# A Hadamard layer's gated product in seven block products, and context keys transposed in another place

### Which function is being tuned?

```python
def _L0_attn_ref(x, w_qkv, w_swiglu, w_out):
    ...
    uv = y @ w_swiglu.T
    ...
def _L0_ffn_ref(input, SU_ug, SU_dp, Wscale_ug, Wscale_dp, W_up, W_gate, W_down):
    ...
    x = fwht(x * SU_ug) / SCALE
    x_up = x @ W_up.T * (Wscale_ug[:INTER] * SCALE)
    x_gate = x @ W_gate.T * (Wscale_ug[INTER:] * SCALE)
    ...
    x = fwht(x * SU_dp) / SCALE
    x = x @ W_down.T * (Wscale_dp * SCALE)
```

### What was edited?

Layer one's attention part has five pairs in the old form and eleven in seven products, where it had four and twelve. The Hadamard layer has two pairs in the old form and fourteen in seven products, with its butterfly levels beside them, two levels beside each of the first three. The sum of two weight blocks overwrites one of them in place, so that three buffers per pair do in place of four; the scales of the Hadamard layer go into its SiLU and its last products. Scratch for that layer lies in the place of the transposed context keys (KT), so the transposes of the keys move from layer one's attention part to the Hadamard layer's output projection.

```diff
-        self.sevens(c, 4, self.weights4(c.pre, "glu", 0), c.XN, ...
+        self.sevens(c, range(5, 16), c.XN, ...
...
+        self.sevens(c, range(2, 16), c.XH, [TS[0], TS[1], c.XH[:, 0:2, hs(1)], TS[2]],
+                    lambda f: [kt(2400, 256), kt(2656, 256), self.small[:, 432:688]] if f % 2 else
+                    [self.ar(26240 + 256 * i, 256) for i in range(3)], lambda f: self.small[:, 32:32 + H2],
+                    lambda f: c.H[:, 15, hs(1)] if f < 15 else self.ar(26240, H2))
+        c.o = self.residual(c, ("o", 2), ..., lambda h: [("glu", "gated", 2, 14, h), ("level", 3, 3)], 16,
...
         for b in range(1, NB):
-            side += [("prep", b), ("prep_turn", b - 1)]
-        side.append(("prep_turn", NB - 1))
-        yield from beside([("glu", c, g, m, h) for h in range(2) for g in range(2) for m in range(2)] +
-                          [("seven", c, f) for f in range(4, 16)], side)
+            side += [("prep", b)]
+        yield from beside([("glu", c, f // 2, f % 2, h) for h in range(2) for f in range(5)] +
+                          [("seven", c, f) for f in c.fs], side)
...
-        rest = [("fglu", c, 0, 1), ("fglu", c, 1, 1)] + [("fglu", c, f, h) for f in range(2, 16) for h in range(2)]
-        yield from beside(rest, [None, None] + levels)
+        rest = [("fglu", c, 0, 1), ("fglu", c, 1, 1)] + [("seven", c, f) for f in c.fs]
+        sums = [[("token_sums", c), ("weight_sums", c, 2)], [("last_token_sum", c), ("weight_sums", c, 3)]]
+        yield from beside(rest, sums + [levels[n:n + 2] for n in (0, 2, 4)] + levels[6:])
         first, tail = self.norms(c)
-        yield from self.projection(c.o, ([], first))
+        yield from self.projection(c.o, ([[("prep_turn", b), ("prep_turn", b + 1)] for b in (0, 2, 4, 6)], first))
...
-        if p.name == ("o", 0):
-            late = self.at("glu", 7, 1, h)
+        if p.name in (("o", 0), ("o", 2)):
+            late = self.at("glu", "gated", p.name[1], 15, h)
...
     def seven(self, c, f):            # ScalarE
+        if f - 1 in c.fs:
+            self.wait_ge(self.at("glu", "gated", c.n, f - 1, 1))
...
+        scale = self.c["wsg"][:, f:f + 1] if c.n == 2 else 1.0
+        self.e.activation(gate1, gate1, ACT.Silu, scale=scale).then_inc(*self.of("silu", "gated", c.n, f, 1))
...
+    def gate_seven(self, c, f, up, gate):            # VectorE
+        if c.n == 0:
+            return self.e.tensor_tensor(up, up, gate, ALU.mult)
+        return self.e.scalar_tensor_tensor(out=up, in0=up, scalar=self.k.small[:, f:f + 1], in1=gate, op0=ALU.mult, op1=ALU.mult)
...
     def weight_sums(self, c, f):            # GpSimd
-        self.e.tensor_tensor(S1, A21, A22, ALU.add).then_inc(*self.of("folded", "S1", c.n, f))
         self.e.tensor_tensor(S3, A11, A21, ALU.subtract)
+        self.e.tensor_tensor(A21, A21, A22, ALU.add).then_inc(*self.of("folded", "S1", c.n, f))
         self.wait_ge(self.at("folded", "S1", c.n, f))
-        self.e.tensor_tensor(S2, S1, A11, ALU.subtract).then_inc(*self.of("folded", "S2", c.n, f))
+        self.e.tensor_tensor(S2, A21, A11, ALU.subtract).then_inc(*self.of("folded", "S2", c.n, f))
```

More of the change, by code:

```diff
@@ L441, in sub0 @@
         c.G = self.ar(16000, 2, H2)
-        self.sevens(c, 4, self.weights4(c.pre, "glu", 0), c.XN, [self.ar(21600 + 800 * i, 2, H2) for i in range(4)],
-                    [self.ar(24800 + 1024 * i, 4, 256) for i in range(2)], [c.G[:, i, :] for i in range(2)],
-                    [self.ar(20610 + H2 * i, H2) for i in range(2)])
+        self.sevens(c, range(5, 16), c.XN, [self.ar(21600 + 800 * i, 2, H2) for i in range(4)],
+                    lambda f: [self.ar(24800 + 768 * (f % 2) + 256 * i, 256) for i in range(3)], lambda f: c.G[:, f % 2, :],
+                    lambda f: self.ar(20610 + H2 * (f % 2), H2))
         c.rms, c.RX = {"x": (self.x, None), "k": (c.K, c.K), "q": (c.Q, c.Q)}, self.ar(16000, T)
@@ L449, in sub0, with sevens @@
                       piece=(c.pre, "qkv", g), last=(3, 1), base=c.RX) for g in range(3)]
-        c.o = self.residual(c, ("o", 0), lambda k, h: c.H[:, k, hs(h)], lambda h: [("glu", 7, 0, h)], 16,
+        c.o = self.residual(c, ("o", 0), lambda k, h: c.H[:, k, hs(h)], lambda h: [("glu", "gated", 0, 14, h)], 16,
                             lambda m, k: self.slot(self.load(c.pre, "o", m))[:, 128 * k:128 * k + 128], None, "double")
         return c
-    def sevens(self, c, first, w, X, TS, SW, MIX, P5):
-        c.first_seven, c.TS, c.SW, c.MIX, c.P5 = first, TS, SW, MIX, P5
+    def sevens(self, c, fs, X, TS, SW, MIX, P5):
+        c.fs, c.TS, c.SW, c.MIX, c.P5 = fs, TS, SW, MIX, P5
         c.B11, c.B12, c.B21, c.B22 = (X[:, k:k + 2, hs(h)] for k in (0, 2) for h in range(2))
@@ L515, in sub2 @@
         self.norm_of(c, c.XH, c.H[:, 0:4, :], c.H[:, 4, :])
-        c.o = self.residual(c, ("o", 2), lambda k, h: c.H[:, k, hs(h)], lambda h: [("fglu", 15, h), ("level", 3, 3)], 16,
+        kt = lambda at, n: self.KT[:, at:at + n]
+        TS = [kt(800 * i, 800).rearrange("p (a t) -> p a t", a=2) for i in range(3)]
+        self.sevens(c, range(2, 16), c.XH, [TS[0], TS[1], c.XH[:, 0:2, hs(1)], TS[2]],
+                    lambda f: [kt(2400, 256), kt(2656, 256), self.small[:, 432:688]] if f % 2 else
+                    [self.ar(26240 + 256 * i, 256) for i in range(3)], lambda f: self.small[:, 32:32 + H2],
+                    lambda f: c.H[:, 15, hs(1)] if f < 15 else self.ar(26240, H2))
+        c.o = self.residual(c, ("o", 2), lambda k, h: c.H[:, k, hs(h)], lambda h: [("glu", "gated", 2, 14, h), ("level", 3, 3)], 16,
                             lambda m, k: c.B1[:, k, 128 * m:128 * m + 128], None, "down")
@@ L713, in l0_attn @@
         yield from self.projection(c.qkv[0], ([total(0, 3), ("weigh", c, 0)], [sq("q", 0), sc("q", 0), ("gated", c, 0), sq("q", 1)]))
-        side = [[total(1, i) for i in range(4)], [("weigh", c, 1), sc("q", 1)], [("gated", c, 1), ("token_sums", c)],
-                ("weight_sums", c, 4), ("weight_sums", c, 5)] + [("prep", 0)]
+        side = [[total(1, i) for i in range(4)], [("weigh", c, 1), sc("q", 1)], [("gated", c, 1), ("token_sums", c), ("last_token_sum", c)],
+                ("weight_sums", c, 5), ("weight_sums", c, 6)] + [("prep", 0)]
         for b in range(1, NB):
-            side += [("prep", b), ("prep_turn", b - 1)]
-        side.append(("prep_turn", NB - 1))
-        yield from beside([("glu", c, g, m, h) for h in range(2) for g in range(2) for m in range(2)] +
-                          [("seven", c, f) for f in range(4, 16)], side)
+            side += [("prep", b)]
+        yield from beside([("glu", c, f // 2, f % 2, h) for h in range(2) for f in range(5)] +
+                          [("seven", c, f) for f in c.fs], side)
         first, tail = self.norms(c)
@@ L976, in glu_turn @@
 def glu_turn(g, m, h):
-    return h * 4 + 2 * g + m
+    return h * 5 + 2 * g + m
 def glu_item(n):
-    return n % 4 // 2, n % 2, n // 4
+    return n % 5 // 2, n % 5 % 2, n // 5
 class Lane:
@@ L1142, in seven @@
         A11, A12, A21, A22 = self.k.blocks(c, f)
-        S1, S2, S3, S4 = (c.SW[f % 2][:, i, :] for i in range(4))
+        S2, S3, S4 = c.SW(f)
         T1, T2, T3, T4 = c.TS
         self.wait_ge(self.k.loaded(p))
-        self.wait_ge(self.at("glu", "token_sums", c.n))
+        self.wait_ge(self.at("glu", "T4", c.n))
         self.product(c, f, "P1", A11, c.B11, ("silu", "P1", c.n, f))
@@ L1149, in seven @@
         self.product(c, f, "P6", S2, T2, ("glu", "P1+P6", c.n, f))
-        self.product(c, f, "P5", S1, T1, ("silu", "P5", c.n, f))
+        self.product(c, f, "P5", A21, T1, ("silu", "P5", c.n, f))
+        self.wait_ge(self.at("glu", "T3", c.n))
         self.product(c, f, "P7", S3, T3, ("glu", "P1+P6+P7", c.n, f))
@@ L1598, in seven @@
     def seven(self, c, f):
-        gate0, gate1 = c.MIX[f % 2], c.P5[f % 2]
+        gate0, gate1 = c.MIX(f), c.P5(f)
         self.wait_ge(self.at("proj", "P1", c.n, f))
@@ L1602, in seven @@
         self.wait_ge(self.at("proj", "P5", c.n, f))
-        self.copy(c.P5[f % 2], self.ps("proj", "P5", c.n, f)[:, 0:H2], "silu", "P5", c.n, f)
+        if f - 1 in c.fs:
+            self.wait_ge(self.at("glu", "gated", c.n, f - 1, 1))
+        self.copy(c.P5(f), self.ps("proj", "P5", c.n, f)[:, 0:H2], "silu", "P5", c.n, f)
         self.wait_ge(self.at("folded", "gate1", c.n, f))
-        self.e.activation(gate1, gate1, ACT.Silu).then_inc(*self.of("silu", f // 2, f % 2, 1))
+        scale = self.c["wsg"][:, f:f + 1] if c.n == 2 else 1.0
+        self.e.activation(gate1, gate1, ACT.Silu, scale=scale).then_inc(*self.of("silu", "gated", c.n, f, 1))
         self.wait_ge(self.at("glu", "gate0", c.n, f))
-        self.e.activation(gate0, gate0, ACT.Silu).then_inc(*self.of("silu", f // 2, f % 2, 0))
+        self.e.activation(gate0, gate0, ACT.Silu, scale=scale).then_inc(*self.of("silu", "gated", c.n, f, 0))
     def prep_turn(self, b):
@@ L1814, in steps @@
```

(45 more changed lines are left out.)

### What did one profiled run look like?

One profiled execution on the slowest core, in us unless ns is written; L12 is line 12 of the kernel. 1 busy time (PEld: TensorE's weight loads), 2 busy tenths in 40 slices (PEclk: granted clock), 3 DMA queues, 4 the chain that ended last, 5 costly groups with the idle time before them and its releaser, 6 DMA issues.

```text
span 2979.3 us, 37386 instructions
## 1 busy us (share of the span) xinstructions
PE 2833.6 (95%) x14508; PEld 1776.9 (60%) x14508; DVE 1423.5 (48%) x2763; ACT 1024.1 (34%) x2974; POOL 615.8 (21%) x590
## 2 busy tenths in 40 slices
PE   8999988999899999999899899999999989999998
PEld 4555554555666665678655455555554555777767
DVE  4542464412755556611236676676546777111115
ACT  2321262100634334322145222233214573444441
POOL 0151020000200000034112222221000030777760
PEclk9999999999889999999999999999999998999999
DMA  4110112100011110168400000101000102896557
GB/s 177 43 57 22 57 44 82 41 32 0 1 39 61 50 54 29 65 218 303 143 18 24 27 15 22 38 27 51 38 22 29 54 23 66 277 326 219 189 177 186
DMA packets 66677, 249.11 MB, mean 84 GB/s; under 512 B 26554, under 2 KB 28602, under 8 KB 53764
## 3 DMA queue, kind: packets, MB, share of 16 engines
q1 hardware_dynamic: 31776, 177.88, 17.6%
q0 software_dynamic: 31344, 65.30, 6.5%
q10 hardware_dynamic: 3380, 3.53, 0.4%
HBM read 274.53 MB, written 42.13 MB: 106 GB/s over the span
## 4 chain that ended last, share of the span: by engine, by line
PE 78%; DVE 11%; ACT 7%; DMA 2%; issue 1%; POOL 1%; SPq 0%; ACTq 0%; POOLq 0%; DVEq 0%
PE P L1055 28%; PE P L1060 12%; PE P L1467 10%; ACT A L1625 4%; PE P L1066 4%; PE P L1353 4%; PE P L1335 4%; PE P L1137 2%; PE P L1138 2%; PE P L1085 2%; PE P L1068 1%; PE P L1326 1%; DVE A L2152 1%; DVE A L2150 1%; DVE A L2151 1%; PE P L1316 1%
## 5 line engine op out<-in xcount | busy, mean ns | idle before, releaser
L1055 PE MATMUL P<-A,W 128*128 128x400 f32 x1392 | 505.6, 503 | 10.0 <-DVE A L1891 5.8
L1527 ACT ACTIVATE A<-P 128x400 f32<-128x400 f32 (+6 forms) x559 | 290.6, 533 | 560.8 <-PE P L1353 170.9
L1055 PEld LDWEIGHTS P<-A,W 128*128 128x128 f32 x1392 | 263.1, 191 | 210.4 <-issue 12.3
L1055 PE MATMUL P<-X,W 128*128 128x400 f32 x816 | 304.9, 510 | 11.4 <-DMA W<-weights 8.6
L2428 DVE TENSOR_TENSOR A<-P,A 128x128 f32<-128x128 f32 (+1 forms) x141 | 44.8, 318 | 457.4 <-ACT A L1791 457.4
L2489 POOL TENSOR_TENSOR A<-A,small 100x1600 f32<-100x1600 f32 x32 | 91.6, 2862 | 807.6 <-DVE small L2016 807.6
L1055 PEld LDWEIGHTS P<-X,W 128*128 128x128 f32 x816 | 154.5, 193 | 129.1 <-issue 15.7
L1625 ACT ACTIVATE A<-A,small 100x100 f32<-100x100 f32 (+1 forms) x640 | 227.4, 366 | 2.2 <-DVE small L2011 2.2
L1066 PE MATMUL P<-C,A 128*128 128x128 f32 (+5 forms) x1511 | 209.0, 261 | 19.4 <-POOL A L2489 7.0
L1066 PEld LDWEIGHTS P<-C,A 128*128 128x128 f32 (+5 forms) x1511 | 168.1, 141 | 68.8 <-issue 37.6
L1702 ACT ACTIVATE A<-P,small 100x361 f32<-100x361 f32 x256 | 142.6, 561 | 140.7 <-DVE small L2161 140.7
(11 more groups left out here) (314 smaller groups left out, 4520.2 us busy)
## 6 DMA issues: line engine op xcount, KB each, us to landing
W<-weights SPq DMA_DIRECT2D x60, 1024.0 KB, 4.8
A<-experts SPq DMA_DIRECT2D x16, 1536.0 KB, 7.0
W<-experts SPq DMA_DIRECT2D x28, 768.0 KB, 5.4
KT<-experts SPq DMA_DIRECT2D x15, 768.0 KB
W<-weights SPq DMA_DIRECT2D x17, 640.0 KB, 3.9
A<-experts SPq DMA_DIRECT2D x14, 768.0 KB, 4.9
A<-outputs SPq DMA_DIRECT2D x12, 768.0 KB
W<-outputs SPq DMA_DIRECT2D x8, 768.0 KB
```

The costliest lines, as they stand in the source:

```text
L1055: self.e.matmul(out, a, b, start=i == 0, stop=False)
L1527: self.e.activation(out, in_, ACT.Copy).then_inc(*self.of(*item))
```

### How fast was the old version?

| what | value |
|---|---|
| median of 3 runs | 2983.84 us |
| profiled execution, its own time | 2981.1 us |
| its span in the trace | 2979.3 us |
| TensorE busy | 2833.6 us (95%) |
| VectorE busy | 1423.5 us (48%) |
| ScalarE busy | 1024.1 us (34%) |
| GpSimd busy | 615.8 us (21%) |
| mean granted TensorE clock, share of full | 0.976 |

### What did the forecast say?

TensorE was taken to bound the kernel where the change acts: -18.8 us in the Hadamard layer and +1.34 in layer one sum to -17.4, with 2 us allowed for stalls; forecast 2968 us, 2963 to 2975 in 8 of 10 cases.

### Faster or slower?

The kernel now needs 0.68% less time.

The kernel after the change takes 2965.54 us (median of 4 runs, 2962.86 to 2968.05), beside 2984.53 us for the kernel before in the same comparison: 19.0 us less. The ratio is 0.9932, with a 95% interval of 0.9921 to 0.9944. The forecast was 2968 us, 2963 to 2975. The spans of the two traces are 2961.6 and 2979.3 us, 17.7 us apart.

The account below looks back on a forecast made before the run.

Parts of the forecast that it names:

- The main cause: Hadamard layer's gated product: fourteen tile pairs in 14 TensorE products instead of 16 remove 14 x 1.34 = 18.8 us.
- the seams: Allowance of 2 us for stalls at the seams, beside the -17.4 us sum.
- Layer one: the step that failed: Layer one: one old pair more adds 1.34 us of TensorE time.
- The transposes: The 24 context-key transposes are moved, not removed, between two places bound by TensorE; counted as nothing.
- VectorE's turn: Hadamard layer's pairs: 8.6 us with one butterfly level fits TensorE's 9.4; two give 11.1, about 5 us lag over three pairs.
- PSUM: Hadamard layer's product: banks absorb VectorE's lag, since it reads a bank well before its eighth successor is written.
- The strongest way to the other side: VectorE and GpSimd slow each other, all 14 turns take 11.1 us, TensorE waits 24 us; time about 2990 us.
- the output projection needing the last pair only at its sixteenth product: Hadamard layer's output projection: the last pair is needed only at the sixteenth product, 10 us later.

### Why was the prediction right?

**The main cause.** The kernel is faster because fourteen of the Hadamard layer's sixteen tile pairs take 14 matrix products instead of 16 on TensorE, which is busy there in 129.85 of 130 us after the change. With those pairs alone put back to the old form the kernel took 2981.5 us instead of 2965.5, which is 16.0 of the 19.0 us. The forecast was 14 x 1.34 = 18.8 us less something at the seams; in the trace the stretch from the layer's last transform of the tokens to its output projection is 17.8 us shorter (147.0 instead of 164.8), so the seams took 1.0 us, where 2 were allowed.

**Layer one: the step that failed.** The forecast priced one more old pair in layer one at +1.34 us, as two more matrix products of TensorE, because TensorE bounds that stage. It bounds its later part. At the start TensorE had run out of products for the first half of the tokens and waited 4.67 us for VectorE to gate the second, and then ran at a lower clock (0.66 of full between 110 and 115 us) for about 1.8 us of loss. Half of the extra pair needs only the first half of the tokens, and fills that gap. Layer one's output projection came 7.9 us earlier: 4.7 of wait and 1.8 of clock gained, 1.34 paid, and 2.7 from the transposes that left. With four old pairs put back the wait was there again, 4.67 us, and the kernel took 2971.6 us, 6.1 more. The term had the wrong sign: forecast +1.3 us, in the traces 5.2 us less without the transposes.

**The transposes: right.** They were counted as nothing, being moved between two places bound by TensorE. Three transposes of one batch cost TensorE 0.33 us (233.56 to 233.89 in the trace before), 2.7 us for eight, and the Hadamard layer's output projection, 22.4 us early at its first product, is 19.7 early at its last eviction: the same 2.7 us given back. This is read from the two traces; no run moves the transposes alone.

**VectorE's turn: right in kind, too short by 0.6 to 0.7 us.** The forecast estimated a turn of 8.6 us with one butterfly level and 11.1 with two; they take 9.3 and 11.7. Against TensorE's 9.4 the single turn leaves a tenth of a microsecond, so the lag of the three turns with two levels, 3 x (11.7 - 9.4) = about 7 us and not 5, hardly shrinks in the ten single ones. Most of what the estimate lacked is in the trace: the first of the two final multiplications took 1.10 us beside GpSimd's weight sums and 0.64 in the pairs that have none behind them, where the whole turn is 624.00 - 615.20 = 8.80 us. GpSimd's two sums in the turn took 1.03 us each, where the estimate had 0.89 from layer one; why they are longer here is open. The Trainium skill (GPSIMD Engine Reference, section Specifications) says that GpSimd's SBUF interfaces are shared with VectorE, with contention for VectorE's instructions with two SBUF inputs; the trace agrees, with those 1.10 and 0.64 us for one instruction with two SBUF inputs.

**PSUM: right by a hair.** The forecast said that the banks would absorb the lag, since VectorE reads a bank well before its eighth successor is written. They did: TensorE first waits behind the third turn with two levels, and for 0.15 us. But there was nothing left. With all sixteen levels two to a turn, the same work in another order, TensorE waited up to 2.02 us in a turn, went at VectorE's pace of 11.7 us, and the kernel took 2977.4 us, 11.9 more. The strongest way to the other side that the forecast named, all fourteen turns of VectorE at 11.1 us, because VectorE and GpSimd slow each other, did not come: the turns with one level took at most 9.3. What it would have done is real all the same, as the eight long turns in that run show, and the spread of the levels kept it from acting. The forecast also counted on the output projection needing the last pair only at its sixteenth product, 10 us in; that held for the last pair, and the 0.41 us lost there were a wait for the last butterfly level.

**What the forecast left out, and luck.** It had no term for the clock. At the Hadamard layer's entrance sixteen instructions lost 3.0 us, at a granted clock of 0.56 between 465 and 470 us, after the same 2.92 us wait that had no such effect before; eight instructions at 447.7 us had lost 0.7 (5.28 us instead of 4.53). The gain in layer one, 5.2 us without the transposes, and this loss cancel for the larger part, which fits the run without the seven products in the Hadamard layer: with the fifth pair and the moved transposes alone the kernel took 2981.5 us against 2983.8, which can't be told from no change. That a sum which lacked both ended 2.5 us from the measured time is to that extent luck. Another 2 us were given back after the Hadamard layer, but they are what is left of larger swings in code that the change leaves alone: an operation at 749.5 us in the trace before is 19.7 us early, one at 770 us 18.0, one at 1263.9 us 23.1, and the end 17.7. In a single execution each, these have not been traced to one cause, and whether the loss at the entrance comes in every execution is not shown either.

### What carries over to other kernels?

A product cut on the engine that bounds a stage is worth its full count only while every helper's turn is shorter than the new, shorter turn of that engine; work out that turn with the side work that shares the helper, and spread the side work so that no run of long turns exceeds what the buffers hold (here three turns of 11.7 us against 9.4 were just absorbed, eight cost 12 us). Before pricing extra work at its own duration, look for a gap that it could fill: half a tile pair of the old form filled a place where TensorE stood idle for 4.7 us, and the low clock behind the gap, worth 1.8 us, went with it.

### What was not expected of the hardware?

The same wait can leave TensorE's clock alone or halve it. Of the two levels, 2.4 and 1.2 GHz, the trace before shows the full one right after the 2.92 us wait at the Hadamard layer's entrance (six instructions in 2.28 us); after the change, with all of it 7.6 us earlier, the lower one (4.37 us). With all sixteen butterfly levels two to a turn, a change that acts only later, the entrance came at 466.68 instead of 463.39 us and the clock between 460 and 470 us was full again, at 1.00. TensorE's timeline there:

```profile
466.68 2.28 PE L1060 MATMUL P<-A,W 128*128 128x400 f32 x6 [2.92 <-DVE A L2094]
```

The Trainium skill (TensorE: Matmul & The Clock Gate, Part 1) says that the activity window runs freely, so that the point of transition moves with where the work happens to fall in it; these three rows agree, with 1.00, 0.56 and 1.00 after the same wait. Two more entrances, at 463.71 us with the Hadamard layer's old form put back and at 472.43 us with four old pairs put back, were slow (4.37 us for the same six instructions in both): slow entrances lie on both sides of the two fast ones. What sets the clock there is not shown by a run of its own.

GpSimd's and VectorE's operations on SBUF lengthen each other, and in the places read it was the one that started later that grew. In the Hadamard layer a GpSimd weight sum started at 524.02 us and took 0.72 us, VectorE's multiplication of 128x400 at 524.07 and took 1.10 instead of 0.64. In layer one, in the same trace, VectorE's multiplication started at 149.70 us and took 0.57 us, the same GpSimd sum at 149.77 and took 1.10.
